# One block of attention and routed experts on one core: where a batch's token places are computed, when they are scattered, and when the second tile list is made

**Trace summary.** The page is one execution under the profiler, slowest core; times in us unless marked ns, Lnnn a source line. Parts: engine busy times, 40 slices in busy tenths (PEclk is TensorE's granted clock), DMA queues, the critical chain, the costliest instruction groups (busy, mean ns, idle before and its releaser), DMA issues.

```text
span 357.7 us, 7283 instructions
## 1 busy us (share of the span) xinstructions
PE 287.2 (80%) x2264; PEld 209.4 (59%) x2264; DVE 217.1 (61%) x554; ACT 183.1 (51%) x393; POOL 164.9 (46%) x262
## 2 busy tenths in 40 slices
PE   3478899999998978979785359959789999999800
PEld 2134455555554544545432149959789999999800
DVE  5668778788889796888761515882313334433227
ACT  7422476757675763656461235524526666666400
POOL 4140235455655594858649513765613333333310
PEclk9999699999999998999787659987969999999965
DMA  3932282524335342220103121543243545445355
GB/s 91 174 66 65 66 193 57 161 82 147 106 104 158 104 164 67 60 69 16 32 15 90 54 59 38 158 126 107 87 125 97 153 125 165 138 136 158 94 187 180
DMA packets 57255, 38.23 MB, mean 107 GB/s; under 512 B 5240, under 2 KB 52104, under 8 KB 57216
## 3 DMA queue, kind: packets, MB, share of 16 engines
q1 hardware_dynamic: 52880, 31.16, 32.3%
q0 software_dynamic: 2272, 4.69, 3.9%
q10 hardware_dynamic: 2064, 1.91, 2.1%
HBM read 23.58 MB, written 6.75 MB: 85 GB/s over the span
## 4 chain that ended last, share of the span: by engine, by line
PE 45%; DVE 18%; issue 12%; POOL 10%; DMA 8%; ACT 4%; ACTq 1%; SPq 1%; POOLq 0%; DVEq 0%
PE psA L1469 15%; PE psB L1479 8%; DVE negm L916 5%; PE psA L1296 4%; PE psO L1341 4%; PE psB L1321 4%; POOL xs_d L702 3%; PE psM L1276 2%; DMA y_d<-ys,qs 2%; PE psA L1299 2%; DMA xs_d<-pay,dest 2%; POOL probs L642 2%; DMA qs<-xs_d 2%; DVE xn L837 1%; PE psM L1365 1%
## 5 line engine op out<-in xcount | busy, mean ns | idle before, releaser
L480 ACT ACTIVATE probs<-psB 128x512 f32<-128x512 f32 x128 | 71.2, 594 | 35.0 <-PE psB L1321 34.7
L916 DVE TENSOR_REDUCE negm<-psA 128x4 f32<-128x1024 f32 x64 | 78.0, 1222 | 18.2 <-PE psA L1299 17.4
L1469 PE MATMUL psA<-qs,kd 128*128 128x128 f32 x624 | 81.4, 288 | 0.0
L1469 PEld LDWEIGHTS psA<-qs,kd 128*128 128x128 f32 x624 | 78.3, 204 | 0.0
L768 POOL DMA_INDIRECT y_d<-ys,qs x39 | 37.5, 962 | 77.7 <-ACT ys L552 73.2
L1169 DVE TENSOR_TENSOR qs<-psA,kd 128x512 f32<-128x512 f32 x39 | 26.9, 690 | 67.8 <-PE psA L1469 63.1
L642 POOL TENSOR_SCALAR_AFFINE_SELECT probs<-probs 128x512 f32<-128x512 f32 x64 | 39.1, 636 | 37.2 <-ACT probs L480 37.1
L1296 PE MATMUL psA<-kd,qs 96*128 96x512 bf16 x128 | 50.0, 412 | 1.7 <-DVE negm L916 1.5
L1321 PE MATMUL psB<-qs,kd 98*128 98x256 bf16 x256 | 47.3, 285 | 0.7 <-ACT probs L480 0.6
L1479 PE MATMUL psB<-kd,qs 128*128 128x128 f32 x312 | 43.7, 285 | 4.5 <-DVE qs L1169 4.0
L1479 PEld LDWEIGHTS psB<-kd,qs 128*128 128x128 f32 x312 | 40.0, 201 | 5.0 <-DVE qs L1169 5.0
(11 more groups left out here) (187 smaller groups left out, 344.8 us busy)
## 6 DMA issues: line engine op xcount, KB each, us to landing
kd<-in_L_ffn_experts_w_dram SPq DMA_DIRECT2D x39, 256.0 KB, 2.9
w_sb<-in_L_ffn_experts_w_dram SPq DMA_DIRECT2D x8, 512.0 KB, 4.5
kd<-parts SPq DMA_DIRECT2D x96, 32.0 KB
qs<-parts SPq DMA_DIRECT2D x42, 64.0 KB
mod_sb<-mod_d SPq DMA_DIRECT2D x8, 320.0 KB, 4.7
qs<-xs_d SPq DMA_DIRECT2D x39, 65.0 KB, 1.9
pay<-pay SPq DMA_DIRECT2D x8, 128.0 KB
probs<-y_d SPq DMA_DIRECT2D x3, 256.0 KB, 4.5
```

What stands on the lines that cost most here:

```text
L480: nc.scalar.activation(probs[:, kt, n % PRING], psB[:, kt, :].rearrange("p (h q) -> p h q", h=H2), ACT.Exp).then_inc(s["exped"], 1)
L916: nc.vector.tensor_reduce(negm[:, b % 2, :, :, j], psA[:, n % 2].rearrange("p q (h k) -> p q h k", h=H2), AX.X, ALU.max, negate=True).then ...
L1469: last = nc.tensor.matmul(ps[:, k * P:(k + 1) * P], w[:, r, k * P:(k + 1) * P], xsT[:, r], start=True, stop=True)
```

**Starting point.**

| what | value |
|---|---|
| median of 3 runs | 359.72 us (357.95 to 360.33) |
| the profiled execution's own time | 359.48 us |
| its span in the trace | 357.7 us |
| mean granted TensorE clock over the span | 0.906 of full |
| busy share: PE, DVE, ACT, POOL | 80%, 61%, 51%, 46% |

**Computes.**

```python
mod = (silu(c) @ wmod).reshape(8, 6, 1, 128)            # sa, ca, ga, sb, cb, gb per batch; |ga|, |gb| >= 0.25
h = layernorm(x) * (1 + ca) + sa
x = x + ga * attention(h)                                # 16 heads of 8 channels, window of 128, then @ wo + bo
h = layernorm(x) * (1 + cb) + sb
logits = h @ gate                                        # 8 experts
weights, picks = top_k(logits, 2); weights = softmax(weights)
y = sum over the two picks: weight * (silu(h @ w1[e]) * (h @ w3[e])) @ w2[e]
out = x + gb * y
```

**Modification.** Seven edits, all in the order of the work but one:

1. On PE, the ranks of batch s-5 are computed inside `project_out(s-3, s-5)` in slot 1 of steps 5 to 8, in the same turn of `psM` as the output projection; `rank_at` and `count_at` move to columns 480 and 496, which the projection does not use. In steps 5 to 7 a turn of their own (`rank_alone`) goes away. In step 8 the ranks of batch 3 leave the turn of `logits(4)`, which moves from slot 0 to slot 2.
2. On DVE, `place_rows(s-5)` comes after `gate_attn(s-3)` instead of before it, in steps 5 to 8; `logits_copy(4)` moves to slot 2.
3. On DVE, the two compares that mark a batch's two picks become one instruction over both.
4. On SP, `fill_blanks` moves from step 1 to step 6.
5. On POOL, step 8 issues six puts (batch 3 in slots 2 to 5, batch 4's first two in slots 6 and 7) instead of three; the last two of batch 4 come before `x1_sum(6)` and `ln2_rstd(6)`.
6. On POOL, the puts of batches 5 to 7 stand one before and one after each of the scatters 3 to 8, instead of up to two together; `weights_pow(6)` and `weights_pow(7)` come one put later or stand behind it.
7. On DVE, the places of batch 7, the counts for the second list (`late_tiles`) and the list itself (`late_list`) stand at tiles 5, 6 and 7 instead of all three at tile 5.

```diff
@@ sync
-                if step == 1:
+                if step == 6:
                     fill_blanks()
@@ gpsimd
-                    if step == B and j in (2, 4, 6):
-                        put_rows(3, (j - 2) // 4, j // 2 % 2 ^ 1)
+                    if step == B and 2 <= j <= 5:
+                        put_rows(3, (j - 2) // 2, j % 2)
+                    if step == B and j >= 6:
+                        put_rows(4, 0, j % 2)
...
-            put_rows(3, 1, 1)
-            put_rows(4, 0, 0)
+            put_rows(4, 1, 0)
             pad_term(B - 1)
-            put_rows(4, 0, 1)
+            put_rows(4, 1, 1)
             x1_sum(B - 2)
-            put_rows(4, 1, 0)
             ln2_rstd(B - 2)
-            put_rows(4, 1, 1)
@@ vector
-                for k in range(TOPK):
-                    nc.vector.tensor_tensor(pick[:, k, tt], iota_e[:].rearrange("p (o e) -> p o e", o=1).broadcast_to([P, 2, E]),
-                                            topf[:, tt, k:k + 1].broadcast_to([P, 2, E]), ALU.is_equal).then_inc(s["picks_ready"], 1)
+                nc.vector.tensor_tensor(pick[:, :, tt], iota_e[:].rearrange("p (o q e) -> p o q e", o=1, q=1).broadcast_to([P, TOPK, 2, E]),
+                                        topf[:, tt].rearrange("p t (k o) -> p k t o", o=1).broadcast_to([P, TOPK, 2, E]),
+                                        ALU.is_equal).then_inc(s["picks_ready"], 2)
...
-                    if j == 1 and 5 <= step < B:
-                        place_rows(step - 5)
                     if j == 1 and has(step - 3):
                         gate_attn(step - 3)
+                    if j == 1 and step >= 5:
+                        place_rows(step - 5)
...
-                    if j == 0 and step == B:
-                        place_rows(3)
+                    if j == 2 and step == B:
                         logits_copy(4)
-                    if j == 2 and step == B:
                         top2(4)
...
                 if n == 5:
                     place_rows(B - 1)
+                if n == 6:
+                    late_tiles()
+                if n == 7:
                     late_list()
@@ tensor
-                take_late(b, ("t1_ready", 2 * b + 2))
+                if ranked is None:
+                    take_late(b, ("t1_ready", 2 * b + 2))
+                else:
+                    take_late(b, ("t1_ready", 2 * b + 2), ("rank_read", ranked + 1))
+                    rank_rows(ranked)
...
-                    if j == 1 and 5 <= step < B:
-                        rank_alone(step - 5)
                     if j == 1 and has(step - 3):
-                        project_out(step - 3)
+                        project_out(step - 3, step - 5 if step >= 5 else None)
...
-                    if j == 0 and step == B:
-                        logits(4, 3)
+                    if j == 2 and step == B:
+                        logits(4)
```

52 lines of the change are left out of this document (25 added, 27 removed).

**Effect.** The kernel now needs 6.0% less time.

| what | before | after |
|---|---|---|
| median | 359.51 us of 4 runs (357.95 to 360.33) | 337.79 us of 4 runs (336.46 to 339.41) |
| profiled execution, its span | 359.48 us, 357.7 us | 339.41 us, 337.7 us |
| mean granted clock over the span | 0.906 | 0.954 |

The ratio is 0.9403, with a 95% interval of 0.9348 to 0.9457. On another chip the changed kernel gave 337.59 us, ratio 0.9475 (0.9394 to 0.9556).

The account below looks back on a forecast made before the run. No single engine was taken to bound the kernel; time was lost at hand-overs where PE stands still. A 3.5, B 8.1 and C 3.5 us sum to 15.1, so 359.5 us becomes 344.4 us (chance 0.55), range 339.5 to 351.5 us.

Parts of the forecast that it names:

- A: Steps 5 to 7: ranks and projection share one psM turn, so PE's projection no longer waits for DVE; 3.5 us gained.
- Step 6: gain 2.3 us: Step 6: DVE's second row maximum ends at 137.8, so the third starts then instead of at 140.15; 2.3 us gained.
- step 7's "at most" 1.0: Step 7: the same arithmetic on DVE's waits, 0.64 us plus the 0.33 us before it; at most 1.0 us gained.
- step 5's 0.3: Step 5: the rest of the projection's 5.0 us of waits, a few tenths, taken as 0.3 us gained.
- Rival 2: The clock stays up as well, giving 2.3 us at the tiles and 1.5 in step 8: 340.6 us, chance 0.12.
- B: Step 8 to the first tile: earlier h2_scale and last put of batch 4, so an earlier first product; 8.1 us gained.
- C: Tiles up to the second list: POOL's idle time between puts goes and tile 13's tokens come earlier; 3.5 us gained.
- The padding at nothing: Step 6: moving the 975 KB of padding there costs nothing; up to 8.8 us once if needed transfers stood behind it.
- The merged compare at nothing: DVE: one compare instead of two per batch, taken as nothing; bounds 0.3 us lost to 1 us gained.
- the port rule: Step 8: DVE and GpSimd lock shared SBUF ports, each of three more puts costing about one us: 347.5 us.
- Rivals 1 and 3: First: only reordered puts help, 349.5 us, chance 0.17. Third: a hidden transfer delays tile 13 or 0, 350.5 us, 0.11.
- Rival 4: Steps 5 to 8: `max_T` waits up to 5 us each for DVE's read of the ranks: 367.9 us, chance 0.03.

Follow-up runs that it names:

- second and third profile of the kernel before: The kernel before the change, with no edit, run and profiled two more times: 356.75 us and 359.35 us.

**Why the prediction was right and wrong.**

**What bounds the kernel** held: the hand-overs that were named gave the time, and the steady tiles kept what was gained to within 0.7 us.

**A, steps 5 to 7, is the step that failed**: 3.5 us on record, 5.9 in the two profiles, 7.5 against the third profile of the kernel before (60.97 - 53.49). It was mis-sized in "Step 6: gain 2.3 us", step 7's "at most" 1.0 and step 5's 0.3; measured 3.3, 1.8 and 0.85. The mechanism was right (the projection's wait goes, `max_T` takes 1.0 us of it). What I priced was DVE's path to its next row maximum, as if PE's work behind the wait took as long before as after. But the clock was low behind the wait: in step 6 PE was busy 18.13 us before and 16.64 after for the same work, 1.5 us, and of waiting the step gave back 1.8, not 2.3. In step 7 the first profile had no slow stretch, the two others of the kernel before had, 1.6 us. Undoing edits 1 and 2 brought slow stretches into all three steps, and in the kernel with them alone there was none. The window of step 6 with its clock of 0.92 was there to be read before the forecast. That the wait itself lets the clock fall is read from the row of profiles above; no run changed the length of a wait and nothing else.

Step 7 also failed without the clock. The bound of 1.0 us came from DVE's waits, but the wait that went was PE's:

```profile
155.64 0.71 PE L1365 MATMUL psM<-wo_sb,aT 128*128 128x128 f32 x4 [1.83 <-DVE picked L1038]
```

In the first profile, at full clock, PE's idle time in the step fell by 1.5 us (1.80 to 0.28). In step 5 0.4 us are the merged compare's.

**Rival 2** had the clock, but only in part of the places: it gave 2.3 us at the first tiles and 1.5 in step 8. At the tiles the first 32 products took 5.08 us instead of 5.95, 0.9 us. In step 8 the slow stretch of the first profile did go, and steps 5 to 7 were left out. Its 340.6 us are still over what was measured, because it added the clock to B and C and not to A.

**The padding at nothing**: right on the time (ratio 0.9999 alone), though with it in its old place one execution lost 2.6 us, as above. **The merged compare at nothing**: 0.46 us in the trace, inside its bounds.

**The 2.5 us before step 5** had no term in the sum. 2.0 of them are the slow clock of step 1, the other 0.5 the start of the trace (39.16 against 38.65 us). Neither is shown to be an edit's. What they and the profiled execution's 1.6 us over its median say of the forecast: single profiles of this kernel carry a few us of their own, and a range 5 us wide downwards that rests on one profile was too narrow. By edits, the worth adds up to 9.7 (1 and 2 alone), 5.6 (5, in its trace), about 3 (6 and 7: 2.8 us by the medians, 3.1 in POOL's stretch) and 0.5 (3): 18.8 us, against 18.7 us by the ratio 0.9475 of 356.9 and 21.5 us by the ratio 0.9403 of 359.5.

**B** was right in its mechanism, and its 8.0 for 8.1 us is partly luck. `h2_scale` came 2.8 us earlier (2.4 taken, 2.9 the bound), but 1.3 us earlier against the second and third profile of the kernel before (14.3 us after the last row_max there, 15.7 in the first, 13.0 now), and with edits 1 and 2 undone in step 8 alone it is 2.1 us. The first profile had its slow stretch in step 8. Against the others B is 6.2 to 6.6 us, and what it lacks stands in A. The rest held step by step: the last mask, with three puts ahead of it, 2.4 us later relative to `h2_scale` (2.5); the last put 1.9 us behind the end of the mask (2.0); the w1 copy 0.9 us ahead (1.0). That the port rule would make B 5 us did not happen: the eight puts of batches 3 and 4 in the changed kernel took 0.96 to 1.03 us each, those of the kernel before the same. The rule is not refuted, since DVE's `half_max` grew to 1.62 us beside POOL's work in step 6, but PE had other work meanwhile.

**C** was right in kind, 4.2 for 3.5 us. POOL's two pauses went as forecast, and PE's gap at the list fell to 0.75 us (about 1 expected). Tile 13 was reached with a landing of 4.30 us, where the first profile of the kernel before has 4.26; that the two are alike is chance, since landings of 2.4 to 4.4 us occur.

**Rivals 1 and 3** (only the reordered puts help; a hidden transfer sets the end) fell: B and C came whole. **Rival 4** (slower) fell: the new wait of `max_T` was 1.0 us in one of three steps, and it decided from 3 us in each.

**What to carry to other kernels.**

A wait on the engine that bounds a stretch has two prices: its own length, and the slower clock of the work behind it. Read the granted clock of each step beside the wait; where it is under 1.00, compare the busy time of the same work in a step at full clock, and add the difference to what the removed wait gives. And take the profiled execution's own luck into the range: stretches of the same instructions differed by 1 to 2 us here, in two steps of one kernel. Where one engine's issue rate sets the last of a row of transfers, start the row earlier before you make it denser: one tile earlier gave 3 us more, though only 0.7 us of it show ahead of tile 13.

**What the runs showed of the hardware.**

- The granted clock drops in some executions and not in others at the same place of the same code: step 1 at 15.37 us (clock 1.00), 16.45 (0.90) and 17.40 (0.84), step 7 of the kernel before at 17.44 (1.00) and 19.02 (0.91). Where it drops, the slow stretch costs 1.1 to 2.0 us.
- A wait of 2.87 or 2.88 us on PE in step 6 was followed by a slow stretch in each of the five profiles that had it. Waits of 0.94 to 1.04 us, in its place in the eleven others, were followed by none. At tile 13, waits of 2.3 to 4.0 us were followed by a slow stretch in ten profiles, and waits of 0.5 to 1.8 us by none in six. Other places differ: in step 7 a wait of 1.8 us had a slow stretch behind it in four of five profiles, and in step 5 a wait of 0.28 us in two of five.
- A transfer of 4 KB that ACT issued while 975 KB from SP were under way kept PE waiting 1.16 us in one kernel, 0.6 us in the third profile of the kernel before and not at all in three other profiles with the same order.
- POOL's indirect DMAs, where nothing holds them up, mostly follow each other every 1.26 to 1.27 us, 0.96 us busy and 0.30 us between. From the first put among the tiles to the last there are 18 in 24.0 us, with two powers and a wait of 0.93 us, and that is what bounds the last put.
- The last put landed in anything from 2.42 to 4.38 us (15 profiles), in 4.26, 2.61 and 4.28 us in three of the kernel before. What decides it was not tried.
